# A dense expert in 32 tiles of 448 columns, with its down products tile by tile and eight weight pieces in flight

## What was changed

- The dense expert runs in 4 chunks of 4 batches, as 32 tiles of 448 columns. The down products follow each tile after three more tiles, into four banks that stay open over the 8 tiles of a chunk. The up products have three banks. The hidden tiles have four buffers, in the same memory that the routed blocks use later.
- Two weight pieces are split beside each of the first 30 tiles. Eight pieces can be in flight: the raw f32 data is loaded into the places of later experts' split weights. Twelve instead of eight pieces are issued before the mixture's tiles start.
- The bias of the dense output, times its gate, is added to xs in a step of its own in tiles 5 to 20, and the output is one instruction per batch instead of two.
- Routing steps sit in tiles 0 to 8 instead of 0 to 9. The rows of the first two blocks and the biases b2 are loaded after the last early piece instead of eight pieces ahead of it.
- The router's small products move to banks 7 and 3, and the first block's transposes to bank 3; the dense gate is kept twice, as it is (m.p1) and times UNSCALE (m.p1u).
- Half of the context loads of the first attention reuse their semaphores.

```diff
@@ -55,6 +55,7 @@
 PIECE, RAWS = QUARTER // 2, 4
 E_PIECES = 8
 LATE = 8
+RING = 8
 INTEGER = 1.5 * 2.0 ** 23
 CB = 4
 CHUNKS, CW = BATCH // CB, CB * NQ
...
@@ -446,10 +448,10 @@
     with g.block() as block:
         @block.sync
         def _(sp):
-            for n in range(RAWS, 2 * RAWS):
-                sp.wait_ge(m.w_lo, n - RAWS + 1)
+            for n in range(RAWS, RAWS + RING):
+                wait(sp, m.w_lo, piece_room(n))
                 dst, src = piece_load(g, m, n)
-                sp.dma_start(dst, src).then_inc(m.raw_loaded[n % RAWS], 16)
+                sp.dma_start(dst, src).then_inc(m.raw_loaded[n % RING], 16)
         @block.scalar
         def _(act):
...
@@ -1076,7 +1078,24 @@
 def piece_raw(m, n):
-    return m.late[n % 2] if n >= NE * E_PIECES - LATE else m.raw[n % RAWS]
+    if n >= NE * E_PIECES - LATE:
+        return m.late[n % 2]
+    at, i = n // E_PIECES, n % E_PIECES
+    if n < RAWS or at == E - 1:
+        return m.raw[i % RAWS]
+
+    place = min(at + 1, E - 2)
+    half = slice(i % 2 * PIECE * 2, (i % 2 + 1) * PIECE * 2)
+    return (*m.w1, *m.w2)[i // 2][:, place, half].bitcast(F32)
+
+
+def piece_room(n):
+
+
+    late = NE * E_PIECES - LATE
+    if n >= late:
+        return n - 1
+    return n - RAWS + 1 if n >= late - RAWS else n - RING + 1
 def piece_load(g, m, n):
...
@@ -1098,7 +1117,10 @@
 def piece_hi(g, act, m, n):
-    act.wait_ge(m.raw_loaded[n % RAWS], 16 * (n // RAWS + 1))
+    act.wait_ge(m.raw_loaded[n % RING], 16 * (n // RING + 1))
+    if n >= E_PIECES:
+
+        act.wait_ge(m.w_lo, n - 5)
     g.nc.scalar.activation(piece_parts(m, n)[0], piece_raw(m, n), ACT.Copy, scale=W_SCALE).then_inc(m.w_hi, 1)
...
@@ -1305,15 +1328,18 @@
     s = {n: g.sem("m_" + n) for n in names}
     s["rows"], s["stored"] = ([g.sem(f"m_{n}{u}") for u in range(2)] for n in ("rows_loaded", "stored"))
     CT, CHUNKS_D = CHUNK * NQ, BATCH // CHUNK
-    UP_BANKS, RELU_BUFS = 4, 4
-    B_DOWN, B_T = 4, 6
+    UP_BANKS, RELU_BUFS, H_BUFS, LAG = 3, 4, 4, 3
+    B_DOWN = 4
     HALF_F = FT // 2
     N_PIECES = E_PIECES * NE
     EARLY = N_PIECES - LATE
-    PEELED, EXP_AT, ROUTED_AT = 6, 1, 6
+    PEELED, EXP_AT, ROUTED_AT, SHIFT_AT = 6, 1, 5, 5
     with ExitStack() as tmp:
         hr = [sbuf(g, tmp, f"m_hr{i}", [P, CT]) for i in range(RELU_BUFS)]
-        hh = [pair(g, tmp, f"m_h{u}", [P, FT, CT]) for u in range(2)]
+        h_room = sbuf(g, tmp, "m_h", [P, 4 * FF], F16)
+        hh = [[h_room[:, (2 * i + part) * CT:(2 * i + part + 1) * CT] for part in range(2)] for i in range(H_BUFS)]
+        hb = [[h_room[:, (2 * u + part) * FF:(2 * u + part + 1) * FF].rearrange("p (f t) -> p f t", t=P)
+               for part in range(2)] for u in range(2)]
         out_t = m.out_t
...
@@ -1349,7 +1375,10 @@
         dense = [(c, f) for c in range(CHUNKS_D) for f in range(FT)]
-        beside = {i: RAWS + i for i in range(EARLY - RAWS)}
+        beside = {i: range(RAWS + 2 * i, RAWS + 2 * i + 2) for i in range((EARLY - RAWS) // 2)}
+
+        def b_t(j, u):
+            return 3 if isinstance(j, int) and j == 0 else 6 + u
         late = {j: range(EARLY + 2 * j, EARLY + 2 * j + 2) for j in range(LATE // 2)}
...
@@ -1400,16 +1429,18 @@
                     sp.wait_ge(s["b_up"], 2 * j + 2)
                     own_load(j + 2, u)
-                for n in range(2 * RAWS, EARLY):
-
-                    sp.wait_ge(m.w_lo, n - RAWS + 1)
+                for n in range(RAWS + RING, EARLY):
+
+                    sp.wait_ge(m.w_lo, piece_room(n))
+                    if n == 5 * E_PIECES:
+
+                        sp.wait_ge(r.s_tabled, 1)
                     raw_load(n)
-                    if n == EARLY - 8:
-                        sp.wait_ge(s["scattered"], TOP * BATCH * 16)
-                        for u in range(2):
-                            rows_load(u, u)
-                        sp.dma_start(b2, g.w["m_b2"][0:E * D].partition_broadcast(P)).then_inc(s["b2"], 16)
-
+
+                sp.wait_ge(s["scattered"], TOP * BATCH * 16)
+                for u in range(2):
+                    rows_load(u, u)
+                sp.dma_start(b2, g.w["m_b2"][0:E * D].partition_broadcast(P)).then_inc(s["b2"], 16)
                 sp.wait_ge(r.s_tabled, 1)
...
@@ -1462,39 +1493,40 @@
             def _(pe):
                 def up(n):
                     c, f = dense[n]
-                    ps = psum[:, f % UP_BANKS, 0:CT]
                     wait(pe, s["h_hi"], n - UP_BANKS + 1)
                     i = 0
                     for x, wt in terms:
                         for k in range(DK):
-                            last = nc.tensor.matmul(ps, w1_part(wt, E - 1, k, f), g.xT[x][:, k, c * CT:(c + 1) * CT],
-                                                    start=i == 0, stop=i == 3 * DK - 1)
+                            last = nc.tensor.matmul(psum[:, n % UP_BANKS, 0:CT], w1_part(wt, E - 1, k, f),
+                                                    g.xT[x][:, k, c * CT:(c + 1) * CT], start=i == 0, stop=i == 3 * DK - 1)
                             i += 1
                     last.then_inc(s["up"], 1)
                 def down(n):
                     c, f = dense[n]
-                    j, part = f // 4, f % 4
-                    b = c * CHUNK + j
-                    ps = psum[0:NQ, B_DOWN + j, 0:D]
-                    if f == 0:
-                        pe.wait_ge(m.w_lo, E_PIECES)
-                        pe.wait_ge(s["h_lo"], c * FT + FT)
-                    if part == 0:
-                        wait(pe, s["biased"], b - 1)
-                    for k in range(2 * part, 2 * part + 2):
+                    if n == 0:
+                        pe.wait_ge(r.s_chain, 1)
+                    if c == 0 and f % 2 == 0:
+                        pe.wait_ge(m.w_lo, E_PIECES // 2 + f // 2 + 1)
+                    pe.wait_ge(s["h_lo"], n + 1)
+                    for j in range(CHUNK):
+                        if f == 0:
+                            wait(pe, s["added"], (c - 1) * CHUNK + j + 1)
                         for i, (h, wt) in enumerate(terms):
-                            last = nc.tensor.matmul(ps, hh[c % 2][h][:, k, j * NQ:(j + 1) * NQ], w2_part(wt, E - 1, k),
-                                                    start=k == 0 and i == 0, stop=k == FT - 1 and i == 2)
-                    if part == 3:
-                        last.then_inc(s["down"], 1)
+                            last = nc.tensor.matmul(psum[0:NQ, B_DOWN + j, 0:D], hh[n % H_BUFS][h][:, j * NQ:(j + 1) * NQ],
+                                                    w2_part(wt, E - 1, f), start=f == 0 and i == 0,
+                                                    stop=f == FT - 1 and i == 2)
+                        if f == FT - 1:
+                            last.then_inc(s["down"], 1)
                 def transposes(j, u):
                     pe.wait_ge(s["rows"][u], (j - u) * 8 + 16)
                     wait(pe, s["b_x_lo"], j - 1)
+                    if isinstance(j, int) and j == 1:
+                        pe.wait_ge(s["added"], BATCH)
                     for k in range(DK):
-                        last = nc.tensor.transpose(psum[:, B_T + u, k * P:(k + 1) * P], xb[u][:, k * P:(k + 1) * P],
+                        last = nc.tensor.transpose(psum[:, b_t(j, u), k * P:(k + 1) * P], xb[u][:, k * P:(k + 1) * P],
                                                    g.ident[:, :])
                     last.then_inc(s["b_transposed"], 1)
...
@@ -1544,8 +1576,8 @@
                     if n == len(dense):
                         pe.wait_ge(r.s_tabled, 1)
                         transposes(0, 0)
-                    if n >= FT:
-                        down(n - FT)
+                    if n >= LAG:
+                        down(n - LAG)
                 pe.wait_ge(s["h_hi"], len(dense))
                 loop(pe, body, lambda: pe.wait_ge(m.w_lo, N_PIECES))
...
@@ -1554,16 +1586,15 @@
             @block.scalar
             def _(act):
                 for n, (c, f) in enumerate(dense):
-                    ps = psum[:, f % UP_BANKS, 0:CT]
+                    ps = psum[:, n % UP_BANKS, 0:CT]
                     act.wait_ge(s["up"], n + 1)
                     wait(act, s["h_lo"], n - RELU_BUFS + 1)
-                    if f == 0:
-                        wait(act, s["down"], CHUNK * (c - 1))
                     bias = m.b1[:, E, f:f + 1]
-                    nc.scalar.activation(hr[f % RELU_BUFS][:, :], ps, ACT.Relu, bias=bias, scale=UNSCALE).then_inc(s["relu"], 1)
-                    nc.scalar.activation(hh[c % 2][0][:, f, :], ps, ACT.Relu, bias=bias, scale=UNSCALE).then_inc(s["h_hi"], 1)
-                    if n in beside and beside[n] >= RAWS + 2:
-                        piece_hi(g, act, m, beside[n])
+                    nc.scalar.activation(hr[n % RELU_BUFS][:, :], ps, ACT.Relu, bias=bias, scale=UNSCALE).then_inc(s["relu"], 1)
```

(83 more changed lines are left out.)

## The program it belongs to

```python
def _hybrid_moe(x, Wr, br, Wg, bg, W1, b1, W2, b2, D1, d1b, D2, d2b):
    b, s, d = x.shape                       # 16, 112, 256
    t = x.reshape(-1, d)
    rp = softmax(x @ Wr + br)
    gp = softmax(t @ Wg + bg)
    vals, idx = top_k(gp, 2)
    vals = vals / sum(vals)
    cw = zeros((T, E)).at[arange(T)[:, None], idx].add(vals)
    h = relu(einsum('td,edf->tef', t, W1) + b1)     # E = 8, FF = 1024
    eo = einsum('tef,efd->ted', h, W2) + b2
    moe = einsum('te,ted->td', cw, eo).reshape(b, s, d)
    dense = relu(x @ D1 + d1b) @ D2 + d2b
    return rp[..., 0:1] * moe + rp[..., 1:2] * dense

x = x + L0_xattn(layernorm(x), ctx);  x = x + hybrid_moe(layernorm(x))
x = x + L1_xattn(layernorm(x), ctx);  x = x + L1_ffn(layernorm(x))
```

## Baseline

| what | us |
|---|---|
| median of three runs (lowest to highest) | 1487.53 (1484.63 to 1490.49) |
| the profiled execution, its span | 1486.37, 1484.6 |
| first up product of the dense expert starts | 354.0 |
| first subtraction of a hidden tile (L1615) on VectorE starts | 356.2 |
| last dense up product, last dense down product start | 462.7, 469.4 |
| first up product of a routed block starts | 469.5 |
| last up product of a routed block starts | 677.7 |
| PE, DVE, ACT, POOL busy over the span | 1243.3, 985.7, 797.8, 250.7 |

### Its profile

How to read it: one execution, slowest core, us unless ns; L and a number is a source line. 1 busy time by engine, 2 the same in 40 slices (tenths; PEclk the granted TensorE clock), 3 DMA queues, 4 the chain that set the end, 5 groups by cost and what they waited for, 6 DMA issues and landing times. The chain is left out here.

```text
span 1484.6 us, 35373 instructions
## 1 busy us (share of the span) xinstructions
PE 1243.3 (84%) x12272; PEld 928.7 (63%) x12273; DVE 985.7 (66%) x2202; ACT 797.8 (54%) x2034; POOL 250.7 (17%) x263
## 2 busy tenths in 40 slices
PE   2978679836788999994289999999999999986785
PEld 2645445525787888883257777777777777763565
DVE  5834373467885655554767777777777777756998
ACT  2565337634685444441345555555555555556885
POOL 0244224440540111111100000000000000000133
PEclk9979888976999999997599999999999999996887
DMA  8411211111685755554400000000000000001000
GB/s 234 104 36 40 89 33 31 40 37 36 199 247 182 261 216 212 216 214 140 137 22 12 12 12 11 10 10 10 10 10 10 10 10 0 1 1 61 1 25 25
DMA packets 52314, 110.25 MB, mean 74 GB/s; under 512 B 5786, under 2 KB 28068, under 8 KB 51732
## 3 DMA queue, kind: packets, MB, share of 16 engines
q1 hardware_dynamic: 49012, 100.84, 21.2%
q0 software_dynamic: 3216, 8.28, 1.6%
HBM read 50.78 MB, written 14.71 MB: 44 GB/s over the span
## 5 line engine op out<-in xcount | busy, mean ns | idle before, releaser
L1982 ACT ACTIVATE a_pT<-psum 125x336 f32<-125x336 f32 x256 | 115.1, 450 | 145.2 <-PE psum L1897 145.0
L2031 DVE TENSOR_REDUCE a_max<-psum 112x2 f32<-112x750 f32 x128 | 119.9, 937 | 65.3 <-PE psum L1886 65.3
L1974 ACT ACTIVATE a_p<-psum,a_max 112x375 f32<-112x375 f32 x256 | 146.4, 572 | 8.0 <-DVE a_max L2031 6.9
L1584 ACT ACTIVATE m_xn<-psum,m_b 128x128 f32<-128x128 f32 x280 | 79.9, 368 | 119.8 <-PE psum L1511 116.0
L1897 PE MATMUL psum<-ident,a_p 112*125 112x112 f32 x768 | 137.1, 287 | 6.1 <-DVE a_p L2041 4.6
L1897 PEld LDWEIGHTS psum<-ident,a_p 112*125 112x125 f32 x768 | 110.1, 188 | 36.0 <-DVE a_p L2041 7.6
L2041 DVE TENSOR_SCALAR a_p<-a_p,a_recips 112x375 f32<-112x375 f32 x256 | 112.2, 440 | 5.0
L1813 POOL TENSOR_TENSOR a_base<-xs,a_bo 112x256 f32<-112x256 f32 x16 | 13.6, 853 | 529.7 <-DVE xs L2058 529.7
L841 ACT ACTIVATE a0h_p<-psum 125x896 f32<-125x896 f32 x96 | 86.4, 923 | 29.3 <-PE psum L931 29.0
L1967 ACT ACTIVATE a_kT_hi<-psum 128x375 f16<-128x375 f32 x128 | 62.1, 486 | 73.7 <-PE psum L1869 73.7
L1911 PE MATMUL psum<-a_pT,a_v 125*64 125x112 f32 x1536 | 101.7, 268 | 0.0
(11 more groups left out here) (303 smaller groups left out, 3796.7 us busy)
## 6 DMA issues: line engine op xcount, KB each, us to landing
m_raw<-m_w_in SPq DMA_DIRECT2D x64, 256.0 KB, 3.7
m_raw<-m_w_hi SPq DMA_DIRECT2D x18, 512.0 KB
m_raw<-m_w_lo SPq DMA_DIRECT2D x18, 512.0 KB
xT_hi<-m_w_hi SPq DMA_DIRECT2D x17, 512.0 KB, 2.9
xT_lo<-m_w_lo SPq DMA_DIRECT2D x17, 512.0 KB, 3.9
a0h_vb<-a_v SPq DMA_DIRECT2D x16, 421.9 KB
a0kv_ctx<-ctx_in SPq DMA_DIRECT2D x16, 375.0 KB, 7.5
a_ctx<-ctx_in SPq DMA_DIRECT2D x16, 375.0 KB, 3.0
```

Of the source, the lines that this page charges most:

```text
L1584: last = nc.scalar.activation(br[half][:, f * P:(f + 1) * P], psum[:, 2 * u + half, f * P:(f + 1) * P], ACT.Relu, bias=m.b1[:, e, half * H ...
L1974: nc.scalar.activation(pf[h % P_BUFS][:, :], psum[0:NQ, h % 4, 0:NK], ACT.Exp, bias=neg_max[h // 2 % 4][:, h % 2:h % 2 + 1], accum_out=sum ...
L1982: nc.scalar.activation(pT[h % T_BUFS][:, :], ps_pt, ACT.Copy).then_inc(s["p_out"], 1)
L2031: v.tensor_reduce(neg_max[h // 2 % 4][:, :], psum[0:NQ, first:first + 2, 0:NK], AX.X, ALU.max, negate=True).then_inc(s["max"], 1)
```

## Timing with the edit

Faster: a run takes 0.74% less time than it did.

| kernel | median us | lowest to highest | runs |
|---|---|---|---|
| before | 1485.97 | 1484.63 to 1490.49 | 5 |
| changed | 1475.76 | 1475.21 to 1476.82 | 5 |

The ratio is 0.9926, with a 95% interval of 0.9909 to 0.9943: 10.2 us less. In the two traces the dense part ends 11.9 us earlier (the first routed block starts at 457.6 instead of 469.5), the 35 routed blocks take the same time (to 666.0 instead of 677.7), and about 1 us is lost behind them.

What follows compares the result with a forecast made beforehand. VectorE's routing and pieces bound the dense expert's start: positions at 388.5, then 63 us of tiles less 3, ending near 449, 20 us earlier; 5 us taken back for transfers leaves about 15: 1472 us, range 1463 to 1482.

Steps and rivals of the forecast that it cites:

- The step that named the cause: Dense expert: down weights early in memory and down products tile by tile remove most of about 33 us of idle time.
- the 33 us of idle time: TensorE's down products: about 33 us lost, 15.8 to hidden tiles' low part and 14.8 to pieces of dense down weights.
- the dense part is where the time changes: The change acts between 354 and 469.5 us, the dense expert; everything behind it should only move.
- VectorE's routing bounds its start: Early dense expert: TensorE does only 20 products in 10 us, as VectorE is busy 9.21 us with routing and pieces.
- The routing positions: On VectorE: done at about 388.5 instead of 380.5, behind eight tiles with two pieces each and about 15 us of routing.
- 60 us of products behind the routing positions: Dense expert on TensorE: some 24 tiles left at 2.64 us, 63 us, less some 3 for up products already done.
- the 3 us of up products done: Dense expert on TensorE: some 3 us off the 63 us of remaining tiles, for up products already done.
- The 5 us given back for transfers: End of dense expert: 36 pieces and scatter need near 55 us; first block's loads then follow the last piece; 5 us back.
- VectorE's subtractions: Dense expert on VectorE: from 64 x 0.39 us to 32 x 0.62 us, 5 us less.

## Looking back

### Why the prediction held, and which of its steps did not

The forecast was 1472 us (1463 to 1482), faster by 15 us; the time is 1475.76, faster by 10.2. The direction and the range hold. The step that named the cause does not, one term is missing, and the sum came this close in part by luck.

- **The main cause is the transfers of the weight pieces and their order.** In the kernel before, ScalarE waited 12.0 us for pieces in the dense part. The kernel before with eight pieces in flight instead of four, and SyncE's wait for the scatter moved behind the last piece, took 1474.84 us against 1485.56 for the kernel before beside it, as much as the whole change. Its dense part, up to the first routed block, is 12.2 us shorter: TensorE is idle for 7.7 us less, and is 4.5 us faster with the same products, as the granted clock is 0.94 instead of 0.90. The eight pieces alone gave nothing (1486.05): SyncE, which issues in order, stood at its wait for the scatter from 426.5 to 439.7, and ScalarE then waited 9.82 us for a piece. The new order alone, with four in flight, was not run; in the kernel before the scatter was done when SyncE reached that wait, at 439.4. Taken back from the changed kernel, the eight pieces cost 5.0 us (1480.81). The Trainium skill ("DMA: Bandwidth & Descriptors", section "Anatomy of one DMA — SWDGE (gpsimd) path") says that any semaphore wait of a DMA happens on the issuing sequencer before dispatch; the 13 us of SyncE agree, on its own queue.
- **The step that failed: what the 33 us of idle time were.** The prediction added up 15.8 us that the down products waited for the low part of hidden tiles and 14.8 us that they waited for the dense down weights, which the change would load early. First, these are the same gaps, seen once by the matmuls and once by the weight loads: TensorE's matmuls were idle for 25.8 us in the whole stage, 17.6 of them ahead of down products. Second, the 14.8 us were not for the dense down weights. They lie all over the stage: 4.6 us between 380 and 400, 4.1 between 400 and 430, 6.1 from 430 on, long after those weights were split. One such gap in the kernel before, engine by engine (cut to the instructions that matter):

```profile
449.16 0.63 ACT L1102 ACTIVATE m_w_hi<-m_raw 128x512 f16<-128x512 f32 x1 [2.76 <-DMA m_raw<-m_w_in]
...
449.82 0.69 DVE L1109 SCALAR_TENSOR_TENSOR m_w_lo<-m_raw,m_w_hi 128x512 f16<-128x512 f32 x1 [3.00 <-ACT m_w_hi L1102]
...
452.19 0.38 DVE L1615 TENSOR_TENSOR m_h_lo<-m_hr,m_h_hi 128x224 f16<-128x224 f32 x1
...
452.64 0.17 PEld L1488 LDWEIGHTS psum<-m_w_hi,m_h_hi 128*112 128x112 f16 x1 [3.63 <-DVE m_w_lo L1109]
...
452.68 0.43 PE L1488 MATMUL psum<-m_w_hi,m_h_hi 128*112 128x256 f16 x1 [3.41 <-DVE m_h_lo L1615]
```

ScalarE waited for a transfer, VectorE for ScalarE's part of that piece, and TensorE for the last hidden tile of a chunk, whose low part stood in VectorE's queue behind it. The profile put the weight load's wait down to the instruction that came last. The gap ahead of 390 has the same chain (ScalarE 2.65 us, VectorE 1.00, TensorE 4.40); the first one, 3.7 us ahead of 374.4, falls while VectorE still works on the routing. The prediction had no term for the eight pieces in flight, and counted transfers only as a cost.
- **Right: that the dense part is where the time changes, and that VectorE's routing bounds its start.** The routing positions were forecast for 388.5 and were done at 389.0.
- **Missing: the waits for outputs, and the clock behind them.** The four banks of down products stay taken until VectorE has read them. VectorE, in order, reached the outputs of the first chunk at 397.5, behind routing, pieces and bias steps, and TensorE waited 8.97 us; two later chunks cost 1.56 and 1.15 us. From 392 to 402, in the first wait and behind it, the granted clock was 0.50, its lower level. With the first four outputs moved up to VectorE's tile 8 the first wait fell to 0.70 us, but the kernel took 1477.3: waits of 1.68 and 3.99 us came up later, the scatter ended 7.6 us later, and the first block's rows and weights are queued behind it. With the weights issued ahead of that queue as well it took 1476.1, which the spread does not tell from either.
- **Luck in the sum.** The forecast had 60 us of products behind the routing positions, at 2.64 us per tile of 448 columns, a pace read from a kernel whose TensorE was not full. It took 68.5 us, from 389.1 to 457.6. From 404 to 414 the changed kernel did 75 products, 18 of them per tile, so a tile takes 2.4 us. As an estimate from these numbers, 24 such tiles less the 3 us of up products done are 54.6 us, the waits for outputs 11.7, and the stretch from 398.1 to 402 at half the clock some 2. The tiles were put at some 6 us too much and the waits at nothing. The 5 us given back for transfers did not show at the end of the stage: the first routed block starts at 457.7, right behind the last down product at 457.6.
- **The 448 columns bring nothing.** VectorE's subtractions fell by 5.0 us as forecast, but with 64 tiles of 224 columns, and the rest of the change, the kernel took 1471.55 us, 4.2 less than with 32 of 448. That version has 48 small copies on ScalarE that move its later code, and differs in two more points that come with the size: the routing ends sooner, since half as many pieces stand ahead of it, and two chunks share the banks in turn, so that there is no wait for outputs. Which of these counts most was not isolated.
- **The down products three tiles behind help where the tiles are narrow, but not by ending sooner.** At 224 columns a lag of eight tiles instead of three took 1476.62 us, 5.1 more. Its last down product starts only 1.1 us later (453.1 against 452.0). Its scatter ends 7 us later, and TensorE waits 4.7 us for the first blocks' rows and weights instead of 1.0. In another pair of kernels, which also differ in the lag alone, the down products end together (452.6 and 452.7). So these pairs do not bear out that an earlier start of the down products fills TensorE's idle time; why the scatter ends later is open. With 448 columns the lag was not tried. The gains do not add up: eight pieces in flight with the new order are worth 10.7 us in the kernel before, and the eight pieces only 5.0 us in the changed one, which with four in flight is still 5.2 us faster than the kernel before.

### What to carry to other kernels

When an engine waits for a semaphore that another engine raises in order, read on: what stood ahead of that instruction, and what did that wait for? Here the chain led from TensorE over VectorE and ScalarE to a transfer. And before idle times are added up, see whether two rows show the same gap. Before more transfers are put in flight, look through the issuing engine's queue for waits in the middle of it; one wait for something else makes the depth worthless. And when two kernels differ behind the stage that was edited, compare the stage, not the total, and shift the code before judging the edit.

### What the runs showed of the hardware that was not expected

- **Where a loop lies in an engine's instruction stream can cost more than the edit under test.** Two kernels with 224 columns, alike but for 48 one-column copies that ScalarE runs while it idles, took 1480.05 and 1471.55 us; a second such pair, with a lag of eight tiles, took 1482.84 and 1476.62. In the slower kernel of the first pair ScalarE waited 20.1 us for nothing that the profile shows in the loop of the second attention, up to 2.6 us at a time, and one instruction queue carried 59 packets instead of 35. The Trainium skill ("Runtime: NRT & Kernel Launch", section "Instruction fetch mechanics") states that a taken branch whose target is outside the current two pages forces a fetch of the page before execution goes on; the extra packets and waits agree with it, though no run here varied the place step by step.
- **The scatter slowed when the products ahead of its end were sped up.** With the outputs earlier, the 32 scatter instructions of GpSimd ended at 448.5 instead of 440.9, though the positions were ready at the same time, while the transfers' share rose from 0.78 to 0.96 between 404 and 414. That one causes the other was not isolated.
- **A wait of TensorE is paid for at the clock too.** In the stretch from 394 to 404, which begins in the wait of 8.97 us, the granted clock was 0.60, an average of its levels of 1.2 and 2.4 GHz (0.50 up to 402, 1.00 from there); after the wait the down products took 0.43 us at 398.1 and 0.27 us from 402.5 on.
